# An attention and mixture-of-experts kernel on one core: score products wait for each PSUM bank by itself, and the last two visits of every step change places

## The chip, the cores and the metric

The kernel runs on one core of one Trainium2 chip. The metric is the time of one execution on the device in microseconds (us), lower is better. TensorE (PE) multiplies matrices into PSUM, VectorE (DVE) and ScalarE (ACT) read and write PSUM, GpSimd (POOL) works on SBUF alone, SyncE (SP) issues most transfers.

## The reference

One block of a transformer on x of shape (4, 1024, 256) in float32: modulated layer norm, attention with 16 heads of 64, a residual, a second modulated norm, and a top-1 mixture of 16 experts with capacity 256. The part that the change touches is the attention:

```python
scores = jnp.einsum('bqhd,bkhd->bhqk', q, k)
scores = jnp.where(causal_mask, -jnp.inf, scores)
attn = jax.nn.softmax(scores, axis=-2)
z = jnp.einsum('bhqk,bkhd->bqhd', attn, v)
```

The softmax runs over the queries (axis -2), so each key has a maximum and a sum over all queries at or after it.

## The kernel before

**Blocks and banks.** Attention is done for one pair of heads of one batch at a time. The 1024 keys are cut into eight blocks `kb` of 128. The scores of block kb lie transposed, keys on the 128 partitions and the queries from kb*128 to 1024 along the row, so block 0 is 1024 wide, block 1 896, and so on down to block 7 with 128. Each of the two heads has a PSUM tensor `SC[h]` of 1024 float32 columns, that is two banks of 512: the lower (columns 0 to 511) and the upper (512 to 1023). A matmul writes one bank at most, so a block that begins below query 512 is computed in two pieces, queries up to 512 and queries from 512. `COLUMN` says where a block begins in `SC[h]`. Block 2 has columns 256 to 1023, block 3 has 384 to 1023, block 4 has 0 to 511 (lower bank only), block 5 has 640 to 1023 (upper bank only), block 6 has 0 to 255 and block 7 has 0 to 127 (both lower).

**Visits.** What stands in `SC[h]` at one time is a visit. `VISITS` (L138) is (0), (1), (2, 6), (4, 5), (3, 7): five times per step `SC` is filled by PE (`score`, L901 to L915), reduced by DVE (`reduce`, L1617 to L1631: mask added, row minimum or maximum taken, the scores written back in place, the extreme left in `nm`) and turned into `E` by ACT (`exponentials`, L1242 to L1252), which also sums the row into `rs`. Each piece of a block is three products (high and low halves of Q and K) for each of two heads, that is six matmuls of 64 rows.

**The waits between them.** `score(visit)` waits once, ahead of everything, until the exponentials of the whole visit before have been taken (`before_visit`). Step by step that is ACT's exponential of the last block of that visit, both heads. `reduce` waits until every block of its own visit has been computed (`through_visit`). Where two blocks share the lower bank (`SHARED`: 6 with 2, 7 with 3) DVE also waits for the exponential of the first before it touches the second. Counters `scores_done`, `negmax_done` and `exp_done`, one for each head, rise once per block in the order of the visits.

**Steps.** A step handles one pair of heads of a batch, 32 of them, and mixes four things into one stream per engine, written by hand: the attention of that pair, the projections of the next pair (`q0`, `q1`, `k0`, `k1`, and values `vlead`, `vrest` for two pairs), the layer norm of a tile of the next batch (`ln`, `turn`), and the output projection and second norm of a tile of the batch before (`post`). `SEGS` says which step has what. One step without attention comes first. Then the steps g = 0 to 8 have attention, projection and norm but no `post`; they are called the opening steps below. Steps 9 to 30 have `post` too, 15 of them with `ln` and 7 without; they are called the later steps. Step 31 has no projection and other visits (`LAST_VISITS`, with blocks 4, 5 and 7 in two other banks). After it come the tail of batch 3, the routing and the experts.

**Order in a step on PE.** Visit (0); the weighted sums `weigh(LATE)` of the step before (blocks 2 to 7, 32 instructions); visit (1); turns, and in later steps the output projection (`project_tile`, L952); in opening steps q0 and q1; visit (2, 6); gates, q0, q1, k0 (later) or k0 and vlead (opening); the fourth visit; `weigh(EARLY)` (blocks 0 and 1, 16 instructions); the fifth visit; vlead (later only), vrest, k1.

**Order in a step on DVE and ACT after the third visit.** DVE: reductions of the fourth visit, statistics, the low half of k0, (vlead's values in opening steps,) the reduction of block 3, (vlead's values in later steps, `normalise_tile`,) `scale_rows` where there is `ln`, the reduction of block 7, `scale_values(1)` (blocks 2 and 3), vrest's values, `scale_values(2)` (blocks 4 to 7), then the next step's reduction of block 0. ACT: exponentials of 4 and 5, (take of k0,) exponentials of 3 and 7, take of k1. `scale_values(g)` (L1600, L1603) needs the exponentials of its group, multiplies V by the inverse sums, and `weigh` needs it. POOL splits the next weights (`Wh`, `Wl`, L2010 and L2014) at the end of a step, in later steps behind `h2` (L2106, L2107), which needs `normalise_tile`.

Of the kernel before, what the change touches and what calls it, by code (L numbers as in the profile page):

```python
# [15 lines left out]
P = 128  # L16
B, S, D = 4, 1024, 256
H, DH = 16, 64
# [8 lines left out]
HALF = 512  # L27
# [107 lines left out]

VISITS = [(0,), (1,), (2, 6), (4, 5), (3, 7)]  # L138
COLUMN = [0, P, 2 * P, 3 * P, 0, 5 * P, 0, 0]
SHARED = {6: 2, 7: 3}  # L140

# [14 lines left out]
def visits_of(st):  # L156

    return VISITS if st.has("proj") else LAST_VISITS

# [6 lines left out]
def column_of(st, kb):  # L166

    return (COLUMN if st.has("proj") else LAST_COLUMN)[kb]
# [7 lines left out]
def spare(st, kb):  # L176

    return not st.has("proj") and kb in SPARE


def done_with(st, kb):

    return order_of(st).index(kb) + 1


def through_visit(st, kb):

    return done_with(st, next(visit for visit in visits_of(st) if kb in visit)[-1])


def before_visit(st, visit):

    n = visits_of(st).index(visit)
    same = [v for v in visits_of(st)[:n] if spare(st, v[0]) == spare(st, visit[0])]
    return done_with(st, same[-1][-1]) if same else 0


def opens(st):
# [119 lines left out]
def adaln_block(nc, x_d, wqk_d, wv_d, bv_d, wo_d, bo_d, wg_d, bg_d, w1_d, b1_d, w2_d, b2_d, c_d, wmod_d, out_d):  # L318
    keep = ExitStack()
    with keep:  # L320
# [63 lines left out]
        XQ = sb("XQ", [P, 2, 2, S], F32R, stack=att)  # L384
        XK = sb("XK", [P, 2, 2, S], F32R, stack=att)
# [128 lines left out]
        def score_bank(st, h, kb):  # L514
            return (XA, XB)[h] if spare(st, kb) else SC[h]
# [293 lines left out]
        def _(pe):  # L809
# [58 lines left out]
            def step(st):  # L868
# [31 lines left out]

                def score(visit):  # L901

                    for h in range(2):
                        pe.wait_ge(exp_done[h], st.of("expd", before_visit(st, visit)))
                    for kb in visit:
                        lo = kb * P
                        spans = [(lo, HALF), (HALF, S)] if lo < HALF else [(lo, S)]
                        for n, (a, z) in enumerate(spans):
                            at = column_of(st, kb) + a - lo
                            for t, (kp, qp) in enumerate(((0, 0), (0, 1), (1, 0))):  # L910
                                for h in range(2):
                                    rows = slice(DH * h, DH * h + DH)
                                    last = pe.matmul(score_bank(st, h, kb)[:, at:at + z - a], XK[rows, ap, kp, lo:lo + P],  # L913
                                                     XQ[rows, ap, qp, a:z], start=(t == 0), stop=(t == 2))
                                    if n == len(spans) - 1 and t == 2:  # L915
                                        last.then_inc(scores_done[h], 1)

                def weigh(blocks, done):

# [298 lines left out]
        def _(act):  # L1218
# [20 lines left out]
            def step(st):  # L1239
                pp, ap = st.pp, st.att_par  # L1240

                def exponentials(kb):  # L1242

                    lo = kb * P
                    at = column_of(st, kb)
                    for h in range(2):
                        if h == 0:
                            act.wait_ge(s["pv"], st.of("pv", st.has("late") if kb in LATE else 0))
                        act.wait_ge(negmax_done[h], st.of("negmax", done_with(st, kb)))
                        act.activation(E[:, h, EOFF[kb]:EOFF[kb + 1]], score_bank(st, h, kb)[:, at:at + S - lo], ACT.Exp,  # L1250
                                       bias=nm[:, h, kb:kb + 1], scale=-1.0,
                                       accum_out=rs[:, kb, h:h + 1]).then_inc(exp_done[h], 1)  # L1252
# [93 lines left out]
                    take("k0")  # L1346
                if at_step(st, PICK):
                    exp_lot(0)
                exponentials(4)
                exponentials(5)  # L1350
                if proj and post:
                    take("k0")
                exponentials(3)
                exponentials(7)
                if proj:
                    take("k1")

# [74 lines left out]
        def _(dve):  # L1432
# [142 lines left out]
            def step(st):  # L1575
# [41 lines left out]
                def reduce(visit):  # L1617

                    for kb in visit:
                        lo = kb * P  # L1620
                        at = column_of(st, kb)
                        for h in range(2):
                            dve.wait_ge(scores_done[h], st.of("scores", through_visit(st, kb)))
                            settle(dve, dve_passed)
                            if shared_with(st, kb) is not None:

                                dve.wait_ge(exp_done[h], st.of("expd", done_with(st, shared_with(st, kb))))
                                settle(dve, dve_passed)

                            dve.tensor_tensor_reduce(score_bank(st, h, kb)[:, at:at + S - lo], score_bank(st, h, kb)[:, at:at + S - lo], mask[:, 0:S - lo],  # L1630
                                                     1.0, BIG, ALU.add, ALU.min, nm[:, h, kb:kb + 1]).then_inc(negmax_done[h], 1)  # L1631
# [159 lines left out]
                    take_low("k0")  # L1791
                if proj and not post:
                    take_values("vlead")
                reduce((3,))
                if proj and post:
                    take_values("vlead")
                if post:
                    normalise_tile()
                if ln:
                    scale_rows()  # L1800
                reduce((7,))
                scale_values(1)
                if proj:
                    take_values("vrest")
# [468 lines left out]
```

## Time and profile before

| | |
|---|---|
| Median of 3 runs | 1247.42 us (1246.91 to 1248.38) |
| The profiled execution | 1248.56 us |
| Its span in the profile | 1246.7 us, mean granted PE clock 0.974 |
| PE busy | 1147.6 us (92%) |
| DVE busy | 878.7 us (70%) |
| ACT busy | 693.7 us (56%) |
| POOL busy | 413.2 us (33%) |
| Chain that ended last | PE 70%, ACT 11%, issue 9%, DVE 5%, DMA 2% |

The share of busy time says what an engine did over the whole span; the chain of waits says which work, followed back from the last instruction, everything else waited for. The window from 181.96 to 210.24 us is one opening step, the one from 622.24 to 651.50 us one later step, each from the start of visit (0) to the next. A timeline row gives the start, the busy time, the engine, the line, the operation, what it writes from what, and in brackets how long the engine sat idle before it and what released it.

### The profile page before, as it was taken

What the parts mean: (1) busy time and instruction counts of PE and PEld (TensorE: products, weight loads), DVE (VectorE), ACT (ScalarE), POOL (GpSimd) and SP (SyncE); (2) the same over time, 40 slices, a digit from 0 to 9 for tenths busy, and PEclk for the clock granted to TensorE, in tenths of its full rate; (3) what the DMA queues carried; (4) which work ended last, traced back from release to release, by engine and by line L of the source; (5) the groups of instructions that cost most, each with busy time, mean ns of one, the idle gap of its engine ahead of it and who ended that gap; (6) DMA issues with size and microseconds to landing.
All of it is one profiled execution on the core that took longest, in us unless ns stands there. A gap on an engine that the chain in (4) does not pass through costs nothing.

```text
span 1246.7 us, 24150 instructions
## 1 busy us (share of the span) xinstructions
PE 1147.6 (92%) x7780; PEld 853.4 (68%) x7780; DVE 878.7 (70%) x2033; ACT 693.7 (56%) x1532; POOL 413.2 (33%) x566
## 2 busy tenths in 40 slices
PE   5788888888999999999999999999998966999995
PEld 2566555556666666767666666666666666999995
DVE  6667776756777777777777666767667564877874
ACT  2455555546556555555555555555555125878772
POOL 4221221212332323333333312323334543445453
PEclk8999999999999999999999999999999977999998
DMA  4522202102122212122223222133434585688751
GB/s 156 201 74 73 110 25 110 55 27 64 64 72 72 72 63 73 64 73 64 72 72 91 70 68 82 60 103 121 152 127 159 202 275 198 227 289 272 253 180 30
DMA packets 101790, 143.90 MB, mean 115 GB/s; under 512 B 10432, under 2 KB 72006, under 8 KB 101576
## 3 DMA queue, kind: packets, MB, share of 16 engines
q1 hardware_dynamic: 91608, 113.56, 28.1%
q10 hardware_dynamic: 4464, 16.25, 3.2%
q0 software_dynamic: 5632, 13.01, 2.9%
q8 instruction: 45, 0.74, 0.2%
q14 instruction: 41, 0.34, 0.1%
HBM read 98.69 MB, written 48.00 MB: 118 GB/s over the span
## 4 chain that ended last, share of the span: by engine, by line
PE 70%; ACT 11%; issue 9%; DVE 5%; DMA 2%; POOL 1%; DVEq 0%; SPq 0%; ACTq 0%; POOLq 0%
PE SC L913 19%; PE Z L925 12%; ACT E L1250 10%; PE SC L1172 7%; PE XA L952 7%; PE Z L1207 6%; PE Z L883 5%; PE XB L895 3%; PE XA L883 2%; PE XA L895 2%; PE XB L883 2%; PE SC L865 1%; PE XB L934 1%; DVE nm L1630 1%; PE XB L940 1%
## 5 line engine op out<-in xcount | busy, mean ns | idle before, releaser
L1250 ACT ACTIVATE E<-SC,nm 128x1024 f32<-128x1024 f32 (+2 forms) x506 | 372.1, 742 | 359.1 <-DVE nm L1630 358.9
L1630 DVE CUSTOM_DVE_ANT_0 SC<-SC,mask 128x1024 f32<-128x1024 f32 (+2 forms) x506 | 376.9, 783 | 176.6 <-PE SC L913 147.2
L913 PE MATMUL SC<-XQ,XK 64*128 64x512 f32 (+2 forms) x2286 | 252.0, 356 | 44.2 <-ACT E L1250 43.4
L913 PEld LDWEIGHTS SC<-XQ,XK 64*128 64x128 f32 x2286 | 193.3, 186 | 121.2 <-ACT E L1250 66.4
L925 PE MATMUL Z<-E,vs 128*64 128x512 f32 (+3 forms) x1536 | 263.1, 492 | 0.5 <-DVE vs L1603 0.5
L925 PEld LDWEIGHTS Z<-E,vs 128*64 128x64 f32 x1536 | 102.8, 137 | 143.5 <-issue 128.5
L1250 ACT ACTIVATION_READ_ACCUMULATOR E<-SC,nm 128x1 f32 x506 | 100.2, 198 | 0.0
L952 PE MATMUL XA<-woT,zt 128*128 128x256 f32 x384 | 87.0, 380 | 0.0
L2100 POOL TENSOR_TENSOR prs<-pve,mhalf 128x1 f32<-128x1 f32 x24 | 13.6, 567 | 193.4 <-DVE pve L1589 193.4
L952 PEld LDWEIGHTS XA<-woT,zt 128*128 128x128 f32 x384 | 71.1, 190 | 8.8 <-issue 0.2
L2227 POOL DMA_INDIRECT out<-yb,tok x32 | 48.6, 1519 | 84.6 <-DVE yb L1975 72.9
L1398 ACT ACTIVATE hh<-SC,b1t 128x256 f32<-128x256 f32 x128 | 53.2, 468 | 37.7 <-PE SC L1172 37.7
L1172 PE MATMUL SC<-bTh,W1h 128*128 128x256 f32 x256 | 73.6, 287 | 0.2 <-DVE bTl L1919 0.2
L1172 PE MATMUL SC<-bTl,W1h 128*128 128x256 f32 x256 | 73.5, 287 | 0.0
L1172 PE MATMUL SC<-bTh,W1l 128*128 128x256 f32 x256 | 73.4, 287 | 0.0
L1630 DVE DVE_READ_ACCUMULATOR2_ANT nm<- 128x1 f32 x512 | 72.3, 141 | 0.0
L1207 PE MATMUL Z<-modBr,hhl 128*128 128x256 f32 x248 | 69.9, 282 | 0.0
L1603 DVE TENSOR_TENSOR vs<-V,ri 128x256 f32<-128x256 f32 (+1 forms) x96 | 63.4, 661 | 7.0 <-DVE ri L1600 0.5
L1640 DVE SCALAR_TENSOR_TENSOR XQ<-Z,qkb,XQ 128x512 fp32r<-128x512 f32 x62 | 45.4, 746 | 15.5 <-ACT XQ L1262 15.5
L883 PE MATMUL Z<-hTh,Wh 128*128 128x512 f32 x124 | 52.8, 426 | 3.2 <-DVE hTl L1675 3.2
L1172 PEld LDWEIGHTS SC<-bTh,W1h 128*128 128x128 f32 x256 | 50.0, 196 | 0.6 <-issue 0.6
L1172 PEld LDWEIGHTS SC<-bTl,W1h 128*128 128x128 f32 x256 | 50.1, 196 | 0.0
(297 smaller groups left out, 2354.4 us busy)
## 6 DMA issues: line engine op xcount, KB each, us to landing
W<-in_w SPq DMA_DIRECT2D x32, 1024.0 KB, 8.6
z_s<-zs ACTq DMA_DIRECT2D x31, 512.0 KB, 2.6
zt<-z_s SPq DMA_DIRECT2D x24, 512.0 KB, 3.9
W<-in_wqk SPq DMA_DIRECT2D x33, 257.0 KB, 3.6
slots_s<-zt SPq DMA_DIRECT2D x16, 520.0 KB, 4.0
xb<-slots_s SPq DMA_DIRECT2D x16, 520.0 KB, 3.8
Wv<-in_wv SPq DMA_DIRECT2D x17, 256.0 KB, 2.9
xln<-in_x SPq DMA_DIRECT2D x24, 128.0 KB, 3.1
```

Source lines behind the costliest of these rows:

```text
L883: last = pe.matmul(bank, w[:, pp, c * QK + col:c * QK + col + P], x[:, st.b % 2, c, half * HALF:(half + 1) * HALF], start=(c == 0 and n == ...
L895: last = pe.matmul(bank[:, t * CV:(t + 1) * CV], x[:, st.b % 2, c, tok:tok + P], w[:, c * CV:(c + 1) * CV], start=(c == 0 and n == 0), sto ...
L913: last = pe.matmul(score_bank(st, h, kb)[:, at:at + z - a], XK[rows, ap, kp, lo:lo + P], XQ[rows, ap, qp, a:z], start=(t == 0), stop=(t == 2))
L925: last = pe.matmul(Z[DH * h:DH * h + DH, a:z], vs[:, kb, DH * h:DH * h + DH], E[:, h, EOFF[kb] + a - lo:EOFF[kb] + z - lo], start=(kb == 0 ...
L952: last = pe.matmul(XA[:, 0:D], zt[:, pp, c, :], woT[:, c, :], start=(c == 0), stop=(c == PAIRS - 1))
L1172: last = pe.matmul(hid[m][:, half * CAP:(half + 1) * CAP], w[:, k % 2, c, col:col + P], x[:, k % 2, c, :], start=(c == 0 and n == 0), stop ...
L1207: last = pe.matmul(bank, x, w, start=(m == 0 and n == 0), stop=(m == NM - 1 and n == 2))
L1250: act.activation(E[:, h, EOFF[kb]:EOFF[kb + 1]], score_bank(st, h, kb)[:, at:at + S - lo], ACT.Exp, bias=nm[:, h, kb:kb + 1], scale=-1.0, ...
L1398: last = act.activation(hh[:, k % 2, 2 * m + half, :], hid[m][:, half * CAP:(half + 1) * CAP], ACT.Relu, bias=b1t[:, k, 2 * m + half:2 * m ...
L1603: dve.tensor_tensor(vs[:, k0:k1, :].rearrange("p k (h d) -> p k h d", h=2), V[:, k0:k1, ap, :].rearrange("p k (h d) -> p k h d", h=2), ri[ ...
L1630: dve.tensor_tensor_reduce(score_bank(st, h, kb)[:, at:at + S - lo], score_bank(st, h, kb)[:, at:at + S - lo], mask[:, 0:S - lo], 1.0, BIG ...
L2227: pool.indirect_dma_start(out_rows, bass.IndirectOffsetOnAxis(tok[:, k, i, 0:1], 0), yb[:, k % 2, i, :], None, bounds_check=NT * P - 1, oo ...
```

## The change

The order of the visits in every step with a projection becomes (0), (1), (2, 6), (3, 7), (5, 4), and DVE and ACT reduce and exponentiate in that order. `score` works through the pieces of a visit with the upper bank's first, then the lower bank's, and waits ahead of each bank for the exponentials of those blocks of the visit before that have columns in that bank (`emptied`). For visit (0) the visit before is the last of the step before: its upper bank held block 5 and its lower bank block 4. `reduce` waits only for those blocks of its visit that share a bank with the block it reduces (`scored_with`): block 5 no longer waits for block 4. Step 31 keeps its visits and gets the same waits by bank.

```diff
-VISITS = [(0,), (1,), (2, 6), (4, 5), (3, 7)]
+VISITS = [(0,), (1,), (2, 6), (3, 7), (5, 4)]
...
-def through_visit(st, kb):
-    return done_with(st, next(visit for visit in visits_of(st) if kb in visit)[-1])
-def before_visit(st, visit):
+def spans_of(kb):
+    lo = kb * P
+    return [(HALF, S), (lo, HALF)] if lo < HALF else [(lo, S)]
+def half_of(st, kb, a):
+    return 0 if spare(st, kb) else (column_of(st, kb) + a - kb * P) // HALF
+def halves_of(st, kb):
+    return {half_of(st, kb, a) for a, _ in spans_of(kb)}
+def scored_with(st, kb):
+    visit = next(visit for visit in visits_of(st) if kb in visit)
+    return max(done_with(st, x) for x in visit if halves_of(st, x) & halves_of(st, kb))
+def emptied(st, visit, half):
     n = visits_of(st).index(visit)
     same = [v for v in visits_of(st)[:n] if spare(st, v[0]) == spare(st, visit[0])]
-    return done_with(st, same[-1][-1]) if same else 0
+    if same:
+        return max(done_with(st, x) for x in same[-1] if half in halves_of(st, x))
+    return -1 if half == 1 and st.has("late") else 0
...
                 def score(visit):
-                    for h in range(2):
-                        pe.wait_ge(exp_done[h], st.of("expd", before_visit(st, visit)))
-                    for kb in visit:
+                    pieces = [(kb, a, z) for half in (1, 0) for kb in visit for a, z in spans_of(kb) if half_of(st, kb, a) == half]
+                    waited = None
+                    for kb, a, z in pieces:
+                        half = half_of(st, kb, a)
+                        if half != waited:
+                            for h in range(2):
+                                pe.wait_ge(exp_done[h], st.of("expd", emptied(st, visit, half)))
+                            waited = half
...
ACT
-                exponentials(4)
-                exponentials(5)
+                exponentials(3)
+                exponentials(7)
                 if proj and post:
                     take("k0")
-                exponentials(3)
-                exponentials(7)
+                exponentials(5)
+                exponentials(4)
...
DVE
-                            dve.wait_ge(scores_done[h], st.of("scores", through_visit(st, kb)))
+                            dve.wait_ge(scores_done[h], st.of("scores", scored_with(st, kb)))
...
-                reduce((3,))
+                reduce((5,))
                 if proj and post:
                     take_values("vlead")
                 if post:
                     normalise_tile()
                 if ln:
                     scale_rows()
-                reduce((7,))
+                reduce((4,))
```

## Rows read from the trace of the kernel before

**Rows 1.** Who waited for whom: PE, from 42 to 280 us, total, times, longest

```profile
PE SC L913 <- ACT E L1250: 29.8, 32, 4.1
```

**Rows 2.** The same view, PE, from 280 to 950 us

```profile
PE SC L913 <- ACT E L1250: 11.5, 28, 1.6
```

**Rows 3.** Windows: length; busy PE, PEld, DVE, ACT, POOL (instructions); PEclk; DMA share; GB/s

```profile
181.96:210.24 28.28, 24.98 (x170) 16.77 (x171) 20.03 (x52) 16.62 (x41) 6.64 (x10) 1.00 0.26 95
622.24:651.50 29.26, 28.98 (x195) 20.16 (x194) 21.73 (x58) 16.90 (x41) 8.84 (x14) 1.00 0.21 67
```

**Rows 4.** Timeline of an opening step, fourth visit to the fifth

```profile
197.17 0.90 ACT L1250 ACTIVATE E<-SC,nm 128x768 f32<-128x768 f32 x1
...
199.58 1.49 PE L913 MATMUL SC<-XQ,XK 64*128 64x512 f32 x12 [1.56 <-ACT E L1250]
201.00 3.44 PE L925 MATMUL Z<-E,vs 128*64 128x512 f32 x16
201.22 0.70 DVE L1630 CUSTOM_DVE_ANT_0 SC<-SC,mask 128x512 f32<-128x512 f32 x1 [1.12 <-PE SC L913]
...
203.26 0.20 ACT L1250 ACTIVATION_READ_ACCUMULATOR E<-SC,nm 128x1 f32 x1
...
203.51 0.15 DVE L1663 TENSOR_SCALAR lms<-lss 128x1 f32<-128x1 f32 x1
...
204.24 0.69 DVE L1613 TENSOR_TENSOR V<-XB,bvB 128x512 f32<-128x512 f32 x1
...
204.73 1.57 PE L913 MATMUL SC<-XQ,XK 64*128 64x128 f32 x18 [0.28 <-ACT E L1250]
```

**Rows 5.** Timeline of the same fifth visit, PE alone, in finer windows

```profile
205.09 0.70 PE L913 MATMUL SC<-XQ,XK 64*128 64x512 f32 x4
...
205.84 0.47 PE L913 MATMUL SC<-XQ,XK 64*128 64x128 f32 x6
```

**Rows 6.** Timeline, from that fifth visit to the next step's first reduction

```profile
206.23 0.39 PE L895 MATMUL XA<-Wvh,hTh 128*128 128x256 f32 x1
...
206.47 0.83 DVE L1630 CUSTOM_DVE_ANT_0 SC<-SC,mask 128x640 f32<-128x640 f32 x1 [1.54 <-PE SC L913]
...
208.87 0.19 ACT L1250 ACTIVATION_READ_ACCUMULATOR E<-SC,nm 128x1 f32 x1
...
209.47 0.14 DVE L1630 DVE_READ_ACCUMULATOR2_ANT nm<- 128x1 f32 x1
...
209.91 0.19 ACT L1250 ACTIVATION_READ_ACCUMULATOR E<-SC,nm 128x1 f32 x1
...
210.24 1.66 PE L913 MATMUL SC<-XQ,XK 64*128 64x512 f32 x12 [0.95 <-ACT E L1250]
...
211.04 0.69 DVE L1603 TENSOR_TENSOR vs<-V,ri 128x512 f32<-128x512 f32 x1
...
212.07 1.23 DVE L1630 CUSTOM_DVE_ANT_0 SC<-SC,mask 128x1024 f32<-128x1024 f32 x1 [0.34 <-PE SC L913]
```

**Rows 7.** Timeline of a later step, its fifth visit and the next step's beginning

```profile
616.32 1.58 PE L913 MATMUL SC<-XQ,XK 64*128 64x128 f32 x18 [0.30 <-ACT E L1250]
...
622.24 1.65 PE L913 MATMUL SC<-XQ,XK 64*128 64x512 f32 x12
...
624.20 1.23 DVE L1630 CUSTOM_DVE_ANT_0 SC<-SC,mask 128x1024 f32<-128x1024 f32 x1 [0.23 <-issue]
```

**Rows 8.** Chain of waits, the same step: start, length, engine, tile, line, instructions

```profile
623.89 4.67 PE Z L925 x32
```

**Rows 9.** Timeline of the later step in which POOL's split runs ahead of DVE's scaling

```profile
535.15 1.28 POOL L2014 TENSOR_TENSOR Wl<-W,Wh 128x512 fp32r<-128x512 f32 x1
535.41 1.57 DVE L1603 TENSOR_TENSOR vs<-V,ri 128x512 f32<-128x512 f32 x1
...
536.90 1.22 DVE L1630 CUSTOM_DVE_ANT_0 SC<-SC,mask 128x1024 f32<-128x1024 f32 x1
...
540.74 1.49 PE L913 MATMUL SC<-XQ,XK 64*128 64x384 f32 x12 [0.48 <-ACT E L1250]
```

More of the change, by code:

```diff
@@ L901, in score @@
                 def score(visit):
-                    for h in range(2):
-                        pe.wait_ge(exp_done[h], st.of("expd", before_visit(st, visit)))
-                    for kb in visit:
-                        lo = kb * P
[L907 to L916, printed above, removed]
+                    pieces = [(kb, a, z) for half in (1, 0) for kb in visit for a, z in spans_of(kb) if half_of(st, kb, a) == half]
[6 more added lines that the diff above has]
+                            waited = half
+                        lo = kb * P
+                        at = column_of(st, kb) + a - lo
+                        for t, (kp, qp) in enumerate(((0, 0), (0, 1), (1, 0))):
+                            for h in range(2):
+                                rows = slice(DH * h, DH * h + DH)
+                                last = pe.matmul(score_bank(st, h, kb)[:, at:at + z - a], XK[rows, ap, kp, lo:lo + P],
+                                                 XQ[rows, ap, qp, a:z], start=(t == 0), stop=(t == 2))
+                                if (a, z) == spans_of(kb)[-1] and t == 2:
+                                    last.then_inc(scores_done[h], 1)
                 def weigh(blocks, done):
```

## The prediction

> **What bounds the kernel now.** I read the list of who waited for whom first. PE waits for ACT's exponentials ahead of the score products: 29.8 us in 32 waits between 42 and 280 us [rows 1], but only 11.5 us in 28 waits in the 670 us after that [rows 2]. The windows of one step of each kind say the same: an opening step lasts 28.28 us with PE busy for 24.98 (3.3 us idle), a later step lasts 29.26 us with PE busy for 28.98 (0.28 us idle), both at a granted clock of 1.00, the 2.4 GHz level [rows 3]. So the kernel has two regimes: nine opening steps (g = 0 to 8) bound by the ring score, reduce, exponential, score through one pair of PSUM banks, and 22 later steps bound by PE itself. The timelines then show which waits end last.
>
> **The opening steps, part by part.**
>
> *Fourth visit.* PE sits idle 1.56 us before it and starts at 199.58, released by the exponential of block 6 [rows 4]. The upper bank it needs holds only block 2, whose second head starts at 197.17 and takes 0.90 us [rows 4]; with the accumulator read behind it and the release (0.14 us, as from 209.91 + 0.19 to 210.24 in rows 6) PE may start at about 198.3. The upper piece of block 3 is one 512-wide group of six products, 0.75 us (205.09 to 205.84 in rows 5), so it is done at 199.1, wholly in what was idle. The lower pieces of 3 and 7 must wait for block 6 as today, until 199.58. They are two 128-wide groups: 0.36 us (204.73 to 205.09) and 0.39 us (205.84 to 206.23) [rows 4 to 6], together 0.75, where today's visit takes 201.00 - 199.58 = 1.42 us. `weigh(EARLY)` starts at 200.33, 0.67 us earlier. (Six 128-wide products take about half of what six 512-wide ones take, not a quarter, so I use the groups as timed.)
>
> *Reductions and exponentials of 3 and 7.* DVE starts 0.63 us after the last group begins (205.84 to 206.47), here 199.94 + 0.63 = 200.57. From DVE's start today to the end of block 3's exponentials is 208.87 + 0.19 - 206.47 = 2.59 us, to the end of block 7's 209.91 + 0.19 - 206.47 = 3.63, and DVE itself is free at 3.00 (209.47) [rows 6]. That includes DVE's wait for block 3's exponential before it may touch block 7, which moves along with the pair. So: 203.16, 204.20 and 203.57; to PE add 0.14.
>
> *Fifth visit.* `weigh(EARLY)` keeps its 3.4 us [rows 4] and ends at 203.75. Block 5's upper piece needs block 3's exponentials (203.30) and costs 1.42 - 0.75 = 0.67 us; block 4's needs block 7's (204.34), which has just arrived at 204.4, and costs 0.75. PE reaches vrest at 205.15 and not 206.23: 1.08 us gained.
>
> *From there to the next visit (0).* vrest and k1 end at 209.29 today (210.24 less 0.95 idle), 3.06 us after 206.23 [rows 6]; the last product's own drain is in that, so visit (0) may start after some 3.0 us, at 208.15. Its upper bank needs block 5's exponentials, its lower bank block 4's, 0.75 us later, at 208.9. When are they there? DVE is free at 203.57, does the mean square, low k0 and vlead's values (203.51 to 204.93 today, 1.42 us) [rows 4], so starts block 5 at 205.0. Both heads of 4 and 5 take 203.51 - 201.22 = 2.29 us, by width 1.31 for block 4 and 0.98 for block 5; `scale_rows` lies between with about 0.35. Block 4 starts at 206.35 and DVE ends it at 207.65. Block 4's exponentials end 2.24 us after its reduction began (201.22 to 203.46), so at 208.6, at PE 208.75: in time for 208.9. Visit (0) starts at 208.15 instead of 210.24 and has no stall: 2.1 us gained.
>
> *The next reduction of block 0.* DVE needs 211.04 - 209.47 = 1.57 us from the end of its last reduction to the scaling of blocks 4 to 7 and 0.7 for that, so it is free at 209.95. The scores are ready 1.83 us after visit (0) starts (210.24 to 212.07), at 209.98 [rows 6]. DVE has no time left over, but keeps up: reduction at 210.0 instead of 212.07. What is late next is PE's own stream: visit (0) and its 4.67 us of weighted sums [rows 8] last until 208.15 + 1.6 + 4.67 = 214.4, and block 0's exponentials reach PE 3.84 us after the reduction begins (536.90 to 540.74 in rows 9), at 213.85; DVE could be 0.5 us late without being seen. Visits (1) and (2, 6) keep their waits, as blocks 0 and 1 span both banks.
>
> Sum for the opening steps: 9 x 2.1 = 19 us. Bounds: below, the 1.08 us of the fifth visit alone (9.7 us); above, all idle but block 2's wait of 0.5, 2.5 us a step (22 us).
>
> **The later steps.** PE's idle of 0.30 us before the fifth visit [rows 7] goes: the upper bank is free while `weigh(EARLY)` still runs. The fourth visit becomes 0.08 us longer (0.75 + 0.75 against 1.42). Block 7's exponentials reach PE 3.77 us after the reduction that starts at about 612.9, at 616.7, when block 5's piece is done. vlead would start 0.3 us earlier and visit (0) at 621.9 instead of 622.24. But DVE now takes vlead's values and two normalisations between 5 and 4, and vlead comes from PE after the fifth visit: V at 619.3, block 4's reduction at 620.55 (1.2 us for the three), exponentials at PE 2.38 us later, 622.9. The upper piece of visit (0) is done at 622.65, so PE idles 0.25 us in the middle and ends the visit at 623.65 instead of 623.8. DVE ends block 4 at 621.85 and gets to the scaling of blocks 4 to 7 at 623.4, about 0.5 us later than today.
>
> There POOL is in the way. In the one later step in which POOL's `Wl` started ahead of it (535.15), that scaling took 1.57 us against 0.69 in an opening step [rows 6, 9], DVE's block 0 began at 536.90, PE's visit (1) at 540.74 after 0.48 us idle: 3.84 us from reduction to visit [rows 9]. Here: scaling over at 624.8, block 0 at 624.7 (624.20 today), visit (1) at 624.7 + 3.84 = 628.54, against 623.89 + 4.67 = 628.56 today [rows 7, 8]. The gain is eaten. I take 0 for the 15 later steps with `ln`; in the 7 without it DVE has 0.27 us more and may keep half of the 0.3: 1 us. Bounds: 22 x 0.3 = 6.6 us gained, 22 x 0.3 = 6.6 us lost.
>
> The Trainium skill, "SBUF — State Buffer", section "Who interferes with whom", says that a VectorE instruction with two SBUF inputs contends with a GpSimd instruction that reads SBUF, and that whichever issues first keeps the shared port for its whole length. By that rule every later step pays as 535 did; the rival below gives the time. The trace agrees in that step (1.57 us).
>
> **Waits, queues, transfers.** In each visit PE gets a second pair of waits in the middle. A wait that is already satisfied costs nothing visible: the 32 weighted sums run for 4.67 us in one piece although a wait for the second scaling stands in their middle [rows 8]. Behind an unsatisfied one stand only the lower pieces, which could not run anyway. ACT takes k1 0.5 us later in later steps, needed by DVE only after both reductions of block 0. No DMA issue is moved; SP's loads hang on POOL's splits, which shift by 0.3 us at most against reads a whole step away. Step 31 keeps its order, and its visits wait for the last block in both banks: 0. The tail shifts as a whole.
>
> **Sum.** 19 + 1 = 20 us. The profiled execution took 1248.56 us (span 1246.7 us and 1.9 around it), 1.1 us over the median of 1247.42; 1248.6 - 20 = 1228.6 profiled, and as median **1227 us**.
>
> **Rivals.**
>
> *A, the later steps pay (1232 us).* Scaling behind `Wl`, as in rows 9, with nothing of the 0.3 us kept and 0.2 us lost: 22 x 0.2 = 4.4 us back. For it: 535. Against: PE is 0.15 us ahead when it meets the delay.
>
> *B, the opening steps keep only the fifth visit's gain (1237 us).* DVE, which is the new co-bound, or block 4 (512 wide, exponentials of both heads 1.45 us, against 128 for block 7) holds the next visit (0): 9 x 1.1 = 10 us. My estimate has 0.15 us to spare at block 4 and none at DVE; a delay of 0.3 us would cost 0.3 and not 1, which speaks against.
>
> *C, slower (1250 us).* The mid-visit waits: if each stops PE's queue, so that the next weight load starts only after the release, it costs 0.14 us or more, as every unsatisfied wait does. There are 5 x 31 = 155. At 0.13 us each the gain of 20 is gone; from there the kernel is slower, at 0.15 it takes 1250 us, at 0.28 (the idle of 204.73 in rows 4) 1270. Against it: rows 8, and in an opening step two of five would fall into idle time.
>
> *D, nothing happens (1247 us).* If the exponentials, not the banks, were the ring's length: then the order of the pieces would not matter. Against: the 1.56 us before the fourth visit are waited with an empty upper bank.
>
> **Chances.** Forecast 0.72, A 0.14, B 0.08, C 0.03, D 0.03. The range 1221 to 1236 us takes the opening steps at 1.5 to 2.5 us each (13.5 to 22) and the later ones at 4 us either way, and leaves out B, C and D. A measurement of this kernel tells 0.2% (2.5 us) from no change: faster 0.94, same 0.02, slower 0.04.
>
> **What would show it.** In the changed profile an opening step of about 26.2 us; in it PE's products of the fourth visit in two parts, the first at about 0.3 us after vlead, idle near 0.5 us between them; no idle before the fifth visit and before visit (0); DVE going from the scaling to block 0 without idle. In a later step a length of 29.0 to 29.3 us, a scaling of blocks 4 to 7 of 1.4 to 1.6 us behind `Wl`, and PE idle of 0.2 us inside visit (0). PE's wait for ACT falls from 29.8 to about 12 us before 280 us. It would be wrong if opening steps keep 27 us or more, or if visit (0) shows idle in every step before its upper piece.

## The result: 10.7 us faster, of 20 forecast

| | before | after |
|---|---|---|
| Median of 4 runs | 1247.16 us (1246.13 to 1248.38) | 1236.44 us (1235.39 to 1237.52) |
| Profiled execution, span | 1248.56, 1246.7 us | 1236.81, 1235.1 us |
| Opening step (g = 1 to 6) | 28.28 to 28.31 us | 26.49 to 26.51 us |
| Later step with `ln` | 29.25 to 29.36 us, but 29.78 at 535 us | 29.47 to 29.60 us, mean 29.54 |
| Later step without `ln` | 29.13 us, but g = 26: 30.53 | 29.29 to 29.35 us, but g = 26: 31.45 |

The ratio is 0.9914, interval 0.9897 to 0.9931. The forecast of 1227 us and its range of 1221 to 1236 are missed. The direction is right; half of the gain is absent. Step lengths are distances between the starts of the weighted sums in the chain of waits. For g = 7, the first step of a batch, that distance went from 32.74 to 31.05 us. Over all the profiles of this case (one for each kernel) it lies between 29.6 and 34.0 us, with no relation to the edits that I can see, which is worth up to some 3 us when one profiled execution is compared with that of the kernel before.

Added up: the chain is 15.7 us ahead at its last opening step (301.3 before, 285.6 after) and 10.8 us ahead 22 steps later (946.5 and 935.7). The opening steps gained 15.7 of the 19 us forecast; the later steps, which I had at zero for most and a gain of 1 us in all, gave a third of that back.

The waits of PE after, before 265 us and behind it (total, times, longest; they answer to [rows 1, 2]; the longest of the first view, 4.0 us, lies ahead of 70 us, where one of 4.1 us lay before):

```profile
PE SC L935 <- ACT E L1272: 12.6, 24, 4.0
```

```profile
PE SC L935 <- ACT E L1272: 7.8, 24, 1.2
```

The windows of an opening and a later step, from visit (0) to visit (0) (length; busy PE, PEld, DVE, ACT, POOL; PEclk; DMA share; GB/s), against [rows 3]:

```profile
199.54:226.06 26.52, 25.42 (x171) 16.44 (x170) 20.35 (x52) 16.75 (x42) 4.77 (x8) 1.00 0.21 77
608.39:637.97 29.58, 29.35 (x193) 20.02 (x192) 22.44 (x60) 17.01 (x44) 8.51 (x15) 1.00 0.20 67
```

The opening step lost 2.2 us of PE's idle (3.3 to 1.1) and gained 0.44 us of busy time. The later step has as little idle as before (0.23 against 0.28 us), and PE is "busy" 0.37 us longer although it computes the same products. A matmul row that joins twelve products also holds the pause between the sixth and the seventh, so a stall inside a visit is counted there as busy. The weight-load engine (PEld), which loads the weights for each product, shows it, below. DVE is 0.71 us busier in the later step, and the group of the scalings on the page of after names where:

```profile
L1625 DVE TENSOR_TENSOR vs<-V,ri 128x256 f32<-128x256 f32 (+1 forms) x96 | 75.9, 790 | 6.8
```

That group took 63.4 us (661 ns each) before.

**An opening step after.** Timeline, fourth visit to the next visit (0), against [rows 4, 6]; the rows at 199.53 and 200.36 are the weight-load engine in that visit (0):

```profile
189.57 0.97 PE L935 MATMUL SC<-XQ,XK 64*128 64x512 f32 x6 [0.27 <-ACT E L1272]
190.85 0.89 PE L935 MATMUL SC<-XQ,XK 64*128 64x128 f32 x12 [0.31 <-ACT E L1272]
191.66 3.44 PE L947 MATMUL Z<-E,vs 128*64 128x512 f32 x16
...
195.03 1.58 PE L935 MATMUL SC<-XQ,XK 64*128 64x384 f32 x12
...
196.66 1.30 POOL L2036 TENSOR_TENSOR Wl<-W,Wh 128x512 fp32r<-128x512 f32 x1
...
197.21 0.90 DVE L1691 TENSOR_SCALAR hn<-ha,lrr 128x256 f32<-128x256 f32 x1
198.02 0.69 DVE L1652 CUSTOM_DVE_ANT_0 SC<-SC,mask 128x512 f32<-128x512 f32 x1
...
199.53 0.53 PEld L935 LDWEIGHTS SC<-XQ,XK 64*128 64x128 f32 x6 [0.37 <-issue]
199.54 1.82 PE L935 MATMUL SC<-XQ,XK 64*128 64x512 f32 x12
...
200.36 0.56 PEld L935 LDWEIGHTS SC<-XQ,XK 64*128 64x128 f32 x6 [0.30 <-issue]
```

The 1.56 us of idle before the fourth visit are 0.27 and 0.31 us around its upper piece, and those before the fifth visit and before visit (0) are gone. Two things were not foreseen. `scale_rows` (the row at 197.21) took 0.90 us; it took 0.35 in the step before the change. It issued 0.55 us after POOL's `Wl`, and ended when that one did, give or take 0.15 us. Block 4's reduction came behind it. And visit (0) stops for 0.30 us between its banks.

**A later step after.** Timeline against [rows 7], again with the second set of weight loads of visit (0):

```profile
599.06 3.44 PE L947 MATMUL Z<-E,vs 128*64 128x512 f32 x16
602.43 1.62 PE L935 MATMUL SC<-XQ,XK 64*128 64x384 f32 x12
...
607.00 0.69 DVE L1652 CUSTOM_DVE_ANT_0 SC<-SC,mask 128x512 f32<-128x512 f32 x1
...
608.39 1.96 PE L935 MATMUL SC<-XQ,XK 64*128 64x512 f32 x12
...
609.34 0.57 PEld L935 LDWEIGHTS SC<-XQ,XK 64*128 64x128 f32 x6 [0.43 <-issue]
...
609.63 1.27 POOL L2036 TENSOR_TENSOR Wl<-W,Wh 128x512 fp32r<-128x512 f32 x1
609.84 1.62 DVE L1625 TENSOR_TENSOR vs<-V,ri 128x512 f32<-128x512 f32 x1
610.27 4.74 PE L947 MATMUL Z<-E,vs 128*64 128x256 f32 x32
...
611.38 1.22 DVE L1652 CUSTOM_DVE_ANT_0 SC<-SC,mask 128x1024 f32<-128x1024 f32 x1
...
615.23 1.50 PE L935 MATMUL SC<-XQ,XK 64*128 64x512 f32 x12 [0.21 <-ACT E L1272]
```

What stood only in the step at 535 before [rows 9] stands in this step too: `Wl` starts 0.21 us ahead of the scaling of blocks 4 to 7, and that takes 1.62 us. All 22 later steps after the change show it: `Wl` 0.11 to 0.41 us ahead, the scaling 1.43 to 1.72 us long. Before, in the step of [rows 7], the scaling issued ahead of `Wl`, though 0.07 us behind POOL's cast, and took 1.08 us:

```profile
622.81 0.60 POOL L2010 CAST Wh<-W 128x512 fp32r<-128x512 f32 x1
622.88 1.08 DVE L1603 TENSOR_TENSOR vs<-V,ri 128x512 f32<-128x512 f32 x1
623.50 1.60 POOL L2014 TENSOR_TENSOR Wl<-W,Wh 128x512 fp32r<-128x512 f32 x1
```

Measured from the start of the fourth visit, visit (0) comes 0.23 us earlier than before (10.84 against 11.07), the reduction of block 0 0.80 us later (13.83 against 13.03), and visit (1) 0.36 us later (17.68 against 17.32).

### The profile page after: what moved, and what is told of

It reads as the page before. It is cut to its first block, busy times and chain, and to the rows that moved or that the text cites. A ratio compares the mean times of both kernels' runs of the same rounds, so it can differ in the third digit from the quotient of the medians.

```text
span 1235.1 us, 24373 instructions
## 1 busy us (share of the span) xinstructions
PE 1157.1 (94%) x7780; PEld 846.3 (69%) x7780; DVE 897.3 (73%) x2033; ACT 693.8 (56%) x1532; POOL 409.2 (33%) x566
## 4 chain that ended last, share of the span: by engine, by line
PE 70%; issue 10%; DVE 10%; ACT 6%; DMA 2%; POOL 1%; DVEq 1%; SPq 0%; ACTq 0%; POOLq 0%
PE SC L935 18%; PE Z L947 12%; PE SC L1194 8%; PE Z L1229 7%; PE XA L974 7%; ACT E L1272 6%; PE Z L902 5%; DVE SC L1652 4%; PE XA L902 2%; PE XB L914 2%; PE XA L914 2%; PE XB L902 2%; PE SC L884 1%; DVE vs L1625 1%; PE XB L956 1%
## 5 line engine op out<-in xcount | busy, mean ns | idle before, releaser
L935 PE MATMUL SC<-XQ,XK 64*128 64x512 f32 (+1 forms) x2286 | 265.9, 364 | 24.9 <-ACT E L1272 22.5
L935 PEld LDWEIGHTS SC<-XQ,XK 64*128 64x128 f32 x2286 | 188.8, 187 | 118.3 <-issue 75.1
L1625 DVE TENSOR_TENSOR vs<-V,ri 128x256 f32<-128x256 f32 (+1 forms) x96 | 75.9, 790 | 6.8
```

Of the source, the lines that this page charges most:

```text
L1625: dve.tensor_tensor(vs[:, k0:k1, :].rearrange("p k (h d) -> p k h d", h=2), V[:, k0:k1, ap, :].rearrange("p k (h d) -> p k h d", h=2), ri[ ...
```

## The experiments

### The split of the weights behind the scaling

My theory P: the later steps lose to POOL's `Wl`, which is ahead of the scaling. If POOL's split waits for the scaling of blocks 4 to 7, the collision goes. The rival: block 4's lateness alone does it.

```diff
+                    if st.has("att"):
+                        pool.wait_ge(s["vscaled"], st.of("vscaled", 3))
```

ahead of `split_weights` in later and opening steps.

> The changed kernel, but POOL's split of the next weights (Wh, Wl) waits until DVE has scaled blocks 4 to 7 (one wait more on POOL in each step with attention). Theory P (POOL's Wl holds DVE up: scale_rows 0.90 us in opening steps, the scaling of blocks 4 to 7 1.62 us in later ones): scale_rows 0.35, the scaling 0.69, block 0's reduction 0.8 us earlier in later steps, a later step 29.54 to 29.25 us, an opening step 26.49 to 26.3; 1236.4 to about 1229 us. Theory Q (the late exponentials of block 4 hold PE in the middle of visit (0), and that is the loss of the later steps): a later step stays at 29.5, 1235 to 1236 us.

Measured: 1225.41 us (1224.02 to 1227.31), ratio 0.9829 [0.9816, 0.9843]: 20.9 us under the kernel before, where the change itself is 10.7 under it, and more than theory P promised (1229 us). Opening steps 26.35 us, later steps with `ln` 29.25 on average as expected, without 28.85. In an opening step `scale_rows` is short again, and visit (0), at 1.65 us, has no stall:

```profile
195.85 0.35 DVE L1691 TENSOR_SCALAR hn<-ha,lrr 128x256 f32<-128x256 f32 x1
...
198.20 1.65 PE L935 MATMUL SC<-XQ,XK 64*128 64x512 f32 x12
```

Timeline of a later step:

```profile
603.36 1.96 PE L935 MATMUL SC<-XQ,XK 64*128 64x512 f32 x12
...
604.80 0.69 DVE L1625 TENSOR_TENSOR vs<-V,ri 128x512 f32<-128x512 f32 x1
605.25 4.74 PE L947 MATMUL Z<-E,vs 128*64 128x256 f32 x32
605.48 1.23 DVE L1652 CUSTOM_DVE_ANT_0 SC<-SC,mask 128x1024 f32<-128x1024 f32 x1
...
606.69 1.28 POOL L2036 TENSOR_TENSOR Wl<-W,Wh 128x512 fp32r<-128x512 f32 x1
```

The scaling is back at 0.69 us, the reduction of block 0 begins 2.12 us after visit (0) instead of 2.99, and PE's idle before visit (1) is gone (its waits from 262 to 935 us: 1.3 us in 4, against 7.8 in 24). So the collision is real and costs 0.29 us in a step with `ln` and about 0.45 in one without. It does not explain everything: visit (0) still lasts 1.96 us with the stall in it, and 29.25 us is only what a step took before the change.

The same edit on the kernel before, to see whether the collision cost anything there:

> The kernel before with POOL's split behind DVE's scaling of blocks 4 to 7. Theory P: its scaling shrinks from 0.9 to 1.08 us to 0.69 in later steps, but it has 0.45 us of cover there, so nothing but the step around 535 us (0.5 us) moves: 1246 to 1247 us. A rival under which POOL's split matters by itself and not through the changed order: 1240 us.

Measured: 1245.76 us, ratio 0.9994 [0.9984, 1.0003]. Of the ordinary steps only that of [rows 9] changes, from 29.78 to 29.26 us (in the profiled executions g = 7 and g = 26 are shorter too, 31.31 and 29.98 us against 32.74 and 30.53). A scaling of 1.08 us instead of 0.69 lay beside PE's weighted sums and cost nothing. The same contention has a price only where the change had used up the slack in front of it.

### The two halves of the change apart

The waits by bank alone (with the order of the pieces and the reductions' own waits that belong to them), with block 5 and then 4 in the fourth visit and (3, 7) last:

```diff
-VISITS = [(0,), (1,), (2, 6), (3, 7), (5, 4)]
+VISITS = [(0,), (1,), (2, 6), (5, 4), (3, 7)]
```

> The changed kernel's waits by bank, but the old contents of the visits: (5, 4) fourth and (3, 7) last. Theory P and R (the waits by bank bring the gain, and the exchange of the visits brings the loss of the later steps, since block 4 is 512 wide and ends late): opening steps about 26.5 us as in the changed kernel, later steps 28.95 to 29.0 (the 0.3 us ahead of the fifth visit gone, the end of the step as before), 1225 us. Rival S (the exchange is what brings the gain, since block 5 can be reduced before block 4 is there and nothing waits for a shared bank at the end): opening steps 27.5 us or more, 1238 us or more.

The exchange of the visits alone (with the pieces in the changed order, the upper bank's first), with `scored_with` and `emptied` waiting for the last block of the visit as before:

> The changed kernel's order of visits and pieces, but each bank waits for the whole visit before and each reduction for its whole visit, as before the change. Theory R: the exchange alone loses: opening steps 28.3 to 28.5 us, later steps about 30.2 us (visit (0) waits 0.7 to 1.0 us for block 4's exponentials), 1262 to 1272 us. Rival S: near 1247 us or below.

Measured: the waits alone 1225.78 us (1224.98 to 1225.94), ratio 0.9829 [0.9816, 0.9842]; the exchange alone 1272.83 us, ratio 1.0215 [1.0196, 1.0234]. The first met its 1225 us, the second came out slightly above its 1262 to 1272. Step lengths in us, without g = 7, g = 26 and the step at 535 before (519 with the waits alone, 29.46 us):

| | opening | later, `ln` | later, no `ln` |
|---|---|---|---|
| before | 28.29 | 29.29 | 29.13 |
| waits by bank alone | 26.78 | 28.92 | 28.69 |
| exchange alone | 28.44 | 30.45 | 30.05 |
| both (the change) | 26.50 | 29.54 | 29.32 |

This table is the key to the case. The waits by bank alone bring 20.5 us (median against the median of the kernel before, timed beside it), 0.37 us of it in every later step with `ln`. The exchange on top of them helps an opening step by 0.28 us (2.5 us in nine) and costs a later one 0.62 (13.7 us in 22), 11.2 us net; the medians, each against the kernel before, put it at 9.8. My step "the gain is eaten" hid a gain of 0.37 and a loss of 0.62 behind one zero.

Timeline of a later step with the waits alone; DVE from the values on:

```profile
602.46 0.69 DVE L1635 TENSOR_TENSOR V<-XB,bvB 128x512 f32<-128x512 f32 x1
603.07 0.41 DVE L1723 TENSOR_SCALAR xn<-x,pmv,prs 128x256 f32<-128x256 f32 x1
603.39 0.35 DVE L1691 TENSOR_SCALAR hn<-ha,lrr 128x256 f32<-128x256 f32 x1
...
603.65 0.29 DVE L1652 CUSTOM_DVE_ANT_0 SC<-SC,mask 128x128 f32<-128x128 f32 x1
...
603.86 0.33 DVE L1652 CUSTOM_DVE_ANT_0 SC<-SC,mask 128x128 f32<-128x128 f32 x1
```

What stands between vlead's values and the scalings is block 7, 128 wide, both heads in 0.46 us (603.65 to 604.11). In the changed kernel it is block 4, 512 wide, 1.25 us (607.00 to 608.25). That block sits behind the one thing on DVE that comes from PE late, and everything after it, the two scalings and the next block 0, moves by the difference, 0.8 us.

### Block 4 ahead of the normalisations

If block 4 is late because `normalise_tile` and `scale_rows` stand ahead of it, it should be reduced before them:

```diff
                     take_values("vlead")
+                reduce((4,))
                 if post:
...
                     scale_rows()
-                reduce((4,))
```

> The changed kernel with one edit on DVE alone: the reduction of block 4 stands directly behind vlead's values, ahead of normalise_tile and scale_rows. POOL is not touched, but its split follows normalise_tile in later steps, so it starts about 1.3 us later. Theory P (the port) and Q (block 4 late) both gain here, P for scale_rows in opening steps: it now runs after Wl has ended (197.96), 0.35 us long, and an opening step takes 26.35 us instead of 26.49. Later steps: block 4's exponentials reach PE 0.6 us sooner, no idle inside visit (0), and the scaling starts ahead of Wl, so 28.95 instead of 29.54. 1236.4 to about 1224 us. If only the port counts and not block 4, later steps 29.25 and 1230.

and with the later split as well:

> The same, with POOL's split behind the scaling of blocks 4 to 7 too. With block 4 sooner and no split near the scaling, opening steps 26.35, later steps 28.9: 1222 to 1223 us. Rival: the two edits take away the same loss, and it stays at the better of the two, 1224 to 1225.

Measured: 1229.29 us, ratio 0.9858 [0.9844, 0.9872], and 1224.02 us, ratio 0.9818 [0.9806, 0.9831]. The first missed, with 1224 us expected, and a later step of 28.95 us expected and 29.30 measured, though the stall in visit (0) is gone. The second came 1 us over its 1222 to 1223. Its timeline:

```profile
604.06 1.66 PE L935 MATMUL SC<-XQ,XK 64*128 64x512 f32 x12
...
605.83 1.09 DVE L1625 TENSOR_TENSOR vs<-V,ri 128x512 f32<-128x512 f32 x1
606.46 1.60 POOL L2036 TENSOR_TENSOR Wl<-W,Wh 128x512 fp32r<-128x512 f32 x1
606.84 1.22 DVE L1652 CUSTOM_DVE_ANT_0 SC<-SC,mask 128x1024 f32<-128x1024 f32 x1
...
610.68 1.49 PE L935 MATMUL SC<-XQ,XK 64*128 64x512 f32 x12 [0.29 <-ACT E L1272]
```

Now the scaling is ahead of `Wl`, but issues 0.06 us behind POOL's cast and takes 1.09 us, and the scaling of blocks 2 and 3 now meets POOL's `h2` and takes 0.76 us instead of 0.44; DVE still does the two normalisations and both scalings before block 0, and visit (1) waits 0.29 us. The stall moved one visit on. With the split behind the scaling as well the later step takes 29.02 us, without `ln` 28.86. So in a step with `ln` the two edits add: 0.24 us for block 4's place and 0.29 for the later split, 0.52 together, of the 0.62 that the exchange costs. In a step without `ln` they do not: 0.25 and 0.47 us alone, 0.46 together. The first edit alone also takes the scaling out from behind `Wl`, so it is no clean price of block 4's lateness; the two kernels with the later split are, as they differ by block 4's place alone: 0.23 us in a step with `ln` (29.25 to 29.02) and nothing in one without (28.85 and 28.86), where visit (0) has no stall in either.

The 0.1 us that is left in a step with `ln` stands in PE's own products. In neither kernel does PE wait for a bank in an ordinary later step. The chain gives the fourth visit, (3, 7) here, 1.51 us, and (5, 4) with the waits alone 1.42 us; the fifth takes 1.53 and 1.52. First the kernel with both edits, then the one with the waits alone:

```profile
589.91 1.51 PE SC L935 x18
```

```profile
594.39 1.42 PE SC L935 x12
```

### What the waits cost, and which of them earns

The kernel before with its (satisfied) waits repeated ahead of every piece of every visit, to price rival C:

```diff
                         for n, (a, z) in enumerate(spans):
+                            for h in range(2):
+                                pe.wait_ge(exp_done[h], st.of("expd", before_visit(st, visit)))
```

> The kernel before, with the waits of each visit said again ahead of every piece, all satisfied already (4 or 6 waits more in a visit, some 480 in all). Theory: a satisfied wait costs PE nothing, 1246 us like before. Rival C of the prediction: each costs 0.05 us or more where PE has no idle, 1250 us and more.

Measured: 1247.45 us, ratio 1.0002 [0.9994, 1.0011]. No cost of a satisfied wait can be measured here. (The unsatisfied ones in the middle of a visit, which rival C also priced, this run does not test; the totals of the kernels with waits by bank do.)

The change without the wait by bank across the border of two steps: visit (0) waits for block 4 in both banks.

```diff
-    return -1 if half == 1 and st.has("late") else 0
+    return 0
```

> The changed kernel, but visit (0) waits in both banks for block 4, the last of the step before; the other visits keep their waits by bank. In the changed kernel visit (0) starts at 199.54 in an opening step while block 4 reaches PE at about 200.36: it would start there and end 0.65 us later, an opening step 27.1 us; in a later step it starts at 609.35 instead of 608.39, and the weighted sums hold visit (1) back 0.4 us more: 29.95 us. 1236.4 + 9 x 0.65 + 22 x 0.4 = 1251 us. If the wait across the step's border is worth nothing because DVE is late for block 0 anyway, opening steps stay at 26.5 and the time at 1237.

Measured: 1249.16 us, ratio 1.0018 [1.0008, 1.0028], with 1251 expected: all of the gain and a little more is gone. Opening steps 27.18 to 27.21 us, later ones with `ln` 29.86 to 30.00. PE in an opening step's visit (0):

```profile
203.85 1.65 PE L935 MATMUL SC<-XQ,XK 64*128 64x512 f32 x12 [0.75 <-ACT E L1272]
```

The wait for block 5 alone is worth 0.68 us in an opening and 0.4 us in a later step.

The change with reductions that wait for the whole visit, so that DVE may not begin block 5 before block 4 is computed:

```diff
-    return max(done_with(st, x) for x in visit if halves_of(st, x) & halves_of(st, kb))
+    return done_with(st, visit[-1])
```

> The changed kernel, but each reduction waits for its whole visit, as before the change; PE's waits stay by bank. Block 5's reduction, which starts at 196.22 in an opening step (DVE busy until then), would wait for block 4's scores at about 196.65 + 0.2: 0.6 us later, and with it block 4, its exponentials and PE's lower bank: an opening step 27.0 us. In later steps block 5 is reduced 0.3 to 0.6 us before vlead is there, with slack: 29.54 as before. 1241 us. Rival: DVE has no time to lose nowhere, all steps lengthen by 0.5, 1250.

Measured: 1236.54 us, ratio 0.9922 [0.9903, 0.9941], opening steps 26.53 and later ones with `ln` 29.53 us: nothing lost, where I expected 27.0 and 1241. DVE and POOL in an opening step:

```profile
196.06 1.29 POOL L2036 TENSOR_TENSOR Wl<-W,Wh 128x512 fp32r<-128x512 f32 x1
196.19 0.57 DVE L1652 CUSTOM_DVE_ANT_0 SC<-SC,mask 128x384 f32<-128x384 f32 x1 [0.48 <-PE SC L935]
...
197.19 0.35 DVE L1691 TENSOR_SCALAR hn<-ha,lrr 128x256 f32<-128x256 f32 x1
197.45 0.69 DVE L1652 CUSTOM_DVE_ANT_0 SC<-SC,mask 128x512 f32<-128x512 f32 x1
```

DVE does wait 0.48 us for block 4's products. But `scale_rows` then issues 1.13 us after `Wl` instead of 0.55, and takes 0.35 us instead of 0.90. Block 4 begins 7.20 us after the lower piece of the fourth visit, in the change 7.17. The DVE side of the change bought nothing as it stands: its gain and the collision cancel, and visit (0) lasts 1.83 us with its stall, as in the change. Where block 5 does not wait and `scale_rows` is short as well, in the kernel with the later split, the stall is gone and the step takes 26.35 us instead of 26.50.

### The order by kind of step

The exchange helps where POOL and vlead are not in the way and hurts where they are. So: (3, 7) fourth and (5, 4) last in the opening steps, (5, 4) fourth and (3, 7) last in the later ones, all waits by bank, and the split behind the scaling.

```diff
+POST_VISITS = [(0,), (1,), (2, 6), (5, 4), (3, 7)]
...
-    return VISITS if st.has("proj") else LAST_VISITS
+    if not st.has("proj"):
+        return LAST_VISITS
+    return POST_VISITS if st.has("post") else VISITS
```

> Waits by bank in all steps, visits (3, 7), (5, 4) in opening steps and (5, 4), (3, 7) in later steps, POOL's split behind the scaling. From the two kernels that it is made of: opening steps 26.35 us, later 28.92 and 28.69: 1246.3 - 9 x 1.94 - 15 x 0.34 - 7 x 0.43 = 1220.7, so 1221 us. If the opening steps' 26.35 hang on the later ones or the visits' exchange between steps costs a wait, 1224 or more.

Measured: **1218.8 us** (1218.51 to 1220.28), ratio 0.9778 [0.9765, 0.979], 28 us under the kernel before, which is 17 more than the change gained. The ordinary steps came as expected; of the 2 us beyond the expected 1221, 0.6 lie in g = 26 (29.51 us, against 30.53 before) and 0.5 in the step at 535 us before. Opening steps 26.36, later ones 28.92 with `ln` and 28.67 without. Chain of waits, the weighted sums `weigh(LATE)` of three successive later steps (start, length, engine, tile, line, instructions; the third is cut by the window), 28.92 us apart:

```profile
572.66 4.67 PE Z L950 x32
...
601.58 4.67 PE Z L950 x32
...
630.50 1.54 PE Z L950 x9
```

PE's waits for ACT from 262 to 935 us are:

```profile
PE SC L938 <- ACT E L1275: 1.1, 3, 0.5
```

All three lie ahead of 285 us. Here no wait for a bank is left in the later steps; they are PE's own stream.

## Why the prediction was wrong

**Right.** The two regimes, and where the idle was. The fourth visit came in two parts with about 0.6 us of idle in all against 1.56. The idle before the fifth visit and before visit (0) went. DVE goes from the scaling to block 0 without idle. PE's waits for ACT in the opening part fell to 12.6 us (12 said). A wait that is satisfied costs nothing that can be measured; C falls. The mechanism of the later steps too was named: vlead between 5 and 4, a stall inside visit (0), the scaling behind `Wl`.

**The step that failed: "I take 0 for the 15 later steps with `ln`", and 1 us of gain for the 7 without.** The term measured a loss of 0.25 us in an ordinary step with `ln` (29.29 to 29.54) and 0.19 in one without. By `SEGS` there are 14 steps with `ln` (g = 9 to 22) and not 15; they lost 2.9 us, as the first lost only 0.04 and the one at 535, which had paid before, gained 0.19. g = 23, which has only `turn` left of the norm, lost nothing. The last seven lost 2.0, and 0.92 of that is the one step g = 26 (30.53 to 31.45). Together 4.9 us, where the forecast had a gain of 1: the term was off by about 6 us. Its parts in an ordinary step, from the start of the fourth visit:

- *The scaling "over at 624.8", which is 13.63 us: 13.91.* It started where I had it (12.29, 12.23 forecast), but took 1.62 us, and I had left it 1.4. It ended 1.83 us after `Wl` began, as at 535 [rows 9], and `Wl` began at 12.08. The row at 535 fixes an end relative to `Wl`, not a length, and I had used it as a length, and a short one.
- *The reduction of block 0, "about 0.5 us later": 0.80.* From there the rule read at 535 held exactly: 3.84 us on, visit (1) could begin at 17.67 us, and began at 17.68.
- *"The gain is eaten" as an equality.* I set 628.54 for block 0's exponentials against 628.56 for PE, and took the 0.02 us between them for a zero. PE did arrive as said (weighted sums at 12.72 and 4.67 long: 17.39 us, as 628.56 is). With nothing left to spare, all that DVE was later, 0.3 us, was lost. What the kernels with one half of the change show in its place is a gain of 0.37 us a step from the waits by bank and a loss of 0.62 from the exchange.
- *The 7 steps without `ln`.* I gave them half of the gain because DVE has 0.27 us more. They lost nearly as much as the others, and with the split behind the scaling they came to 28.85: it was the collision that took it, and it doesn't depend on `ln`.

The bounds of plus and minus 0.3 us a step held, but I let the range take only 4 us either way; the full 6.6 us that I had worked out myself would have reached 1235 at the forecast opening steps, and 1240 with the lower end of theirs. Rival A had this mechanism at 0.2 us a step; with what the later steps lost and the opening steps as measured it gives what came. Rival B's 1237 us is closer to the measured time than any other forecast, but only by number: its opening steps would have kept 1.1 us each, and they kept 1.80.

The Trainium skill, "SBUF — State Buffer", section "Who interferes with whom", says that the instruction that issues first keeps the shared port for its whole length. I had the rule beside rival A at a chance of 0.14. It speaks for a collision in every later step whose `Wl` issues first, and the trace agrees: 1.62 us against 0.69 in an opening step.

**The opening steps, 2.1 us each: 1.80.** Nine times 0.3 is 2.7 us of the miss (the chain says 3.3). Half of it is `scale_rows`: I left it at 0.35 us and looked for POOL only in the later steps, though `split_weights` runs in the opening ones too. It took 0.90, and block 4, with 0.15 us to spare in my sum, was late by more than that. The kernel that differs by the later split alone, in which `scale_rows` is short, takes 26.35 us, 0.15 less. The other half is small change in PE's own groups. By the chain, from the lower piece of the fourth visit, the weighted sums began at 0.88 us (0.75 taken), the fifth visit at 4.25 (4.17), vrest at 5.76 (5.57), visit (0) at 8.76 (8.57): 0.19 us, all in the groups of twelve narrow or mixed products, which I had put together from groups of six.

**What stays open.** Why g = 7 varies by up to 4 us, and whether it does so from kernel to kernel or from one execution to the next. And why g = 26 lost 0.92 us, over four times what its neighbours lost.

## What to carry to other kernels

Split a term of zero into its gain and its loss, and ask of each how it could be had alone: here the waits by bank alone were worth 20.5 us, the order by kind of step with the later split 28, and the change as built 10.7. A reorder that hides a wait in one regime has to be read in each regime by the operations that stand just behind a late producer: put the narrow reduction there, not the wide one. And when an engine is moved by half a microsecond, look for what used to start after it on POOL, in every regime.

## What the runs showed of the hardware

- A scaling of 0.69 us that issued 0.21 us after POOL's 128x512 `Wl` (1.27 to 1.30 us) took 1.62 us. In all 22 later steps after the change, with `Wl` 0.11 to 0.41 us ahead, it ended 1.82 to 1.85 us after `Wl` began: the end is fixed, not the length. A `TENSOR_SCALAR` on 128x256 that issued 0.55 us after `Wl` took 0.90 us instead of 0.35.
- What issued second was stretched, on either engine. In the step of [rows 7] before and with block 4 sooner the scaling issued 0.06 to 0.07 us behind POOL's cast (0.60 us) and took 1.08 to 1.09 us; `Wl`, which issued while that scaling ran, took 1.60 instead of 1.28.
- DVE's reductions, which read the scores in PSUM, were not stretched beside `Wl`: 0.57 and 0.60 us for 384 columns with `Wl` under them (opening step of the kernel whose reductions wait for the whole visit), and 0.56 and 0.60 with `Wl` under only the second of them (opening step of the change).
- Satisfied waits ahead of every piece of every visit, 384 more instructions in the trace (24534 against 24150), cost nothing that can be measured (1.0002 [0.9994, 1.0011]). An unsatisfied one shows as 0.14 us between ACT's last instruction and PE's first product behind it (190.71 to 190.85 in the chain of an opening step after).
- A pause inside a group of matmuls is invisible in PE's own rows; the weight loads beside it show it (0.30 and 0.43 us). Busy PE rose by 0.37 us a step with no work added.
